# Attention steps without a loop, and one row-maximum matmul of 256 columns for two of 128

**Profile.** One profiled execution on the slowest core, in us unless ns is written; L12 is line 12 of the kernel. 1 busy time (PEld: TensorE's weight loads), 2 busy tenths in 40 slices (PEclk: granted clock), 3 DMA queues, 4 the chain that ended last, 5 costly groups with the idle time before them and its releaser, 6 DMA issues.

```text
span 1019.8 us, 18367 instructions
## 1 busy us (share of the span) xinstructions
PE 656.6 (64%) x5466; PEld 521.1 (51%) x5466; DVE 781.3 (77%) x2356; ACT 592.7 (58%) x868; POOL 562.6 (55%) x969
## 2 busy tenths in 40 slices
PE   2640367887777867958868859788972502956850
PEld 1320045665655645736646647567862501956740
DVE  5798899999799799889979979999647600656561
ACT  3541968678677767766777866876434100534441
POOL 2250465855836747648546655635136077577753
PEclk9785558989987969979879778789995555979895
DMA  8131021121111111111211211112100025444310
GB/s 264 47 63 20 0 42 22 23 42 22 23 36 26 22 21 34 28 21 21 41 22 21 41 22 21 21 22 83 27 1 0 0 106 195 150 133 133 115 36 12
DMA packets 88053, 50.48 MB, mean 49 GB/s; under 512 B 69403, under 2 KB 82078, under 8 KB 87984
## 3 DMA queue, kind: packets, MB, share of 16 engines
q1 hardware_dynamic: 81968, 32.82, 14.3%
q0 software_dynamic: 6016, 16.92, 5.0%
HBM read 21.12 MB, written 12.35 MB: 33 GB/s over the span
## 4 chain that ended last, share of the span: by engine, by line
DVE 40%; PE 22%; issue 15%; POOL 11%; ACT 9%; DVEq 1%; DMA 1%; ACTq 0%; POOLq 0%; SPq 0%
DVE za L1435 12%; PE yps L816 9%; DVE za L1442 7%; DVE zb L1413 5%; PE tra L794 4%; DVE za L1449 3%; POOL out_x L651 3%; ACT za L1153 3%; POOL rows_d L637 3%; PE tra L790 2%; POOL zb L657 2%; PE score L717 1%; PE score L737 1%; POOL var L657 1%; ACT pt L1126 1%
## 5 line engine op out<-in xcount | busy, mean ns | idle before, releaser
L1435 DVE SCALAR_TENSOR_TENSOR za<-za,acb 128x256 f32<-128x256 f32 (+1 forms) x512 | 212.1, 479 | 2.9 <-ACT za L1119 2.9
L816 PE MATMUL yps<-pt,vone 128*72 128x128 f32 x1536 | 199.4, 286 | 0.0
L737 PE MATMUL score<-opd 32*128 32x128 f16 (+1 forms) x1024 | 87.7, 275 | 166.3 <-DVE mxs L1442 97.3
L816 PEld LDWEIGHTS yps<-pt,vone 128*72 128x72 f32 x1536 | 181.6, 151 | 6.6 <-issue 3.8
L1442 DVE CUSTOM_DVE_ANT_0 za<-score,za 128x256 f32<-128x256 f32 (+1 forms) x512 | 150.4, 354 | 21.4 <-DVE za L1435 19.5
L556 POOL CAST mterm<-mxs 128x4 bf16<-128x4 f32 (+1 forms) x96 | 48.2, 502 | 193.5 <-DVE mxs L1442 180.0
L737 PEld LDWEIGHTS score<-opd 32*128 32x128 f16 x1024 | 32.1, 98 | 221.6 <-DVE mxs L1442 110.1
L1413 DVE TENSOR_SCALAR zb<-score 128x1024 f32<-128x1024 f32 x96 | 113.1, 1218 | 29.3 <-issue 25.6
L794 PE MATMUL tra<-ident,za 128*128 128x128 f32 x768 | 134.0, 303 | 0.0
L1153 ACT ACTIVATE za<-zb 128x1024 f32<-128x1024 f32 x96 | 100.4, 1046 | 35.0 <-DVE zb L1413 34.8
L1126 ACT ACTIVATE pt<-tra 128x512 f32<-128x512 f32 x192 | 106.6, 595 | 15.0 <-PE tra L794 12.6
(11 more groups left out here) (213 smaller groups left out, 1205.2 us busy)
## 6 DMA issues: line engine op xcount, KB each, us to landing
rows_d<-za SPq DMA_DIRECT2D x1, 5280.0 KB, 21.3
za<-rows_d SPq DMA_DIRECT2D x10, 528.0 KB, 3.8
za<-in_w,zb POOLq DMA_INDIRECT x40, 3.8
out_x<-zb,za POOLq DMA_INDIRECT x40, 2.3
xin<-in_x SPq DMA_DIRECT2D x1, 512.0 KB, 5.0
opd<-stk SPq DMA_TRANSPOSE x32, 4.3
rows_d<-big,zb POOLq DMA_INDIRECT x32, 2.4
big<-in_wo SPq DMA_DIRECT2D x1, 256.0 KB
```

The source lines that it names most:

```text
L737: last = nc.tensor.matmul(bank2[:, col:col + width], opd[32 * r:32 * r + 32, par, kind, 0, tt, g, :], opd[32 * r:32 * r + 32, par, kind, 1 ...
L816: last = nc.tensor.matmul(yps[0:YW, col:col + P], vflat[:, par, t, first:first + YW], pt[:, k % 4, n * P:(n + 1) * P], start=(k == 0 and n ...
L1435: last = V.scalar_tensor_tensor(v, v, acb[:, par, tt * H + h:tt * H + h + 1], v, ALU.mult, ALU.mult)
```

**Timings so far.**

| what | value |
|---|---|
| time, median of 3 | 1024.26 us |
| profiled execution: time, span | 1021.7 us, 1019.8 us |
| granted TensorE clock, mean | 0.803 |
| busy over the span: DVE, PE, ACT, POOL | 781.3, 656.6, 592.7, 562.6 us |
| busy in 370 to 440 us: DVE, PE, ACT, POOL | 62.37, 58.10, 52.89, 46.16 of 70 us |
| L790 on PE: matmuls, busy | 768, 83.7 us |
| L1413 on DVE: instructions, idle before, of it released by "issue" | 96, 29.3 us, 25.6 us |
| instructions in all | 18367 |

**Reference program.**

```python
scores_euclid = jnp.einsum('bhtd,bhsd->bhts', q, k) / math.sqrt(D)
...
inner = -jnp.einsum('bhti,bhsi->bhts', q_hyp[..., :1], k_hyp[..., :1]) + jnp.einsum('bhtd,bhsd->bhts', q_hyp[..., 1:], k_hyp[..., 1:])
...
dist = jnp.arccosh(jnp.maximum(-inner, 1.0 + 1e-06))
scores_hyper = -(dist * dist) / curv_k
scores = (1.0 - alpha) * scores_euclid + alpha * scores_hyper
scores = jnp.where(causal[None, None], scores, -jnp.inf)
attn = jax.nn.softmax(scores, axis=-1) * spike_mask
y = jnp.einsum('bhts,bhsd->bhtd', attn, v)
```

**Patch.** The loop of the attention steps is unrolled in all engines that use it, so that the same instructions are executed with constant semaphore counts and addresses and no branch. In `turn`, the row-maximum matmuls of one half chunk are written per head and not per 128 columns. For the first row tile that is the same as before, four of 128 columns. For the second row tile it is two of 256 columns, in which the 128 moving columns of the maximum are read twice.

```diff
@@ steps @@
             step(0, 0, has_prev=False, has_two=False)
             step(1, 1, has_two=False)
-            step(2, 0)
-
-            with eng.Fori(0, (NB - 4) // 2) as i:
-                step(i * 2 + 3, 1)
-                step(i * 2 + 4, 0)
+            for s in range(2, NB - 1):
+                step(s, s % 2)
             step(NB - 1, 1, build=False)
             step(NB, 0, work=False, build=False)
@@ turn @@
-                    for n in range(4):
-                        head = j * len(quads) + n // (tt + 1)
-                        nc.tensor.matmul(tra[j][:, n * P:(n + 1) * P],
-                                         pick[nh][:, head:head + 1].broadcast_to([P, P]), mrow[:, c % 2, :],
+                    for n in range(len(quads)):
+                        head = j * len(quads) + n
+                        width = (tt + 1) * P
+                        nc.tensor.matmul(tra[j][:, n * width:(n + 1) * width].rearrange("p (t q) -> p t q", q=P),
+                                         pick[nh][:, head:head + 1].broadcast_to([P, P]),
+                                         mrow[:, c % 2, :].unsqueeze(1).broadcast_to([P, tt + 1, P]),
                                          start=(n == 0), stop=False)
```

**Predicted.** The prediction took VectorE to bound the attention steps. Removing six holes of 4.3 us, 25.6 us, from 1024.3 us gave 998.7, forecast as 999 us with a range of 986 to 1014 us.

**After the run.** The edit saved 2.8% of the run time.

The changed kernel took 995.25 us, the median of 4 runs (994.85 to 997.98), against 1024.51 us before in the same comparison (1022.58 to 1026.21). The ratio is 0.9721, with a 95% interval of 0.9696 to 0.9745: 29.3 us faster. The profiled execution has a span of 993.1 us, against 1019.8.

The account below looks back on a forecast made before the run.

Parts of the forecast that it names:

- What bounds the kernel: Attention steps, 370 to 440 us: VectorE bounds, busy 62.37 of 70 us; TensorE's scores wait 79.7 us for its row maxima.
- The sum: VectorE's floor instruction in the loop: six holes of 4.3 us each go, 25.6 us saved.
- a gap of 6.2 us: VectorE at the loop boundary, from 430.62 us to the floor at 436.84, of which 4.3 us on average is issue.
- The term left out: VectorE in the unrolled attention steps: its work was claimed to stay the same, with no saving given.
- the rest of each 6.2 us: VectorE's hole beyond the 4.3 us of issue: it could go too, which would make the saving 37 us.
- Part of it coming back: ScalarE and GpSimd use VectorE's hole to catch up, so part of the saving may return as waits on them.
- The matmul: TensorE's row-maximum matmuls: nearly nothing gained, since two of 256 columns and four of 128 both took 0.39 us.
- The feared way to a slower kernel: VectorE fetching straight-line code: 2.7 us in each of twelve steps, 32.4 us against 25.6 saved, ending at 1031 us.

**Why the prediction was right, and where its terms were off.**

The main cause is that VectorE, the engine that sets the pace of the attention steps, no longer returns to the head of a loop. Each of five returns had kept it idle for 4.82 to 5.28 us ahead of its next clamping instruction, 25.3 us in all. With VectorE's program alone written out, and the other engines in their loops, the kernel took 997.67 us, against 1026.75 before beside it (ratio 0.9724); the whole change took 995.25 us (ratio 0.9721), where 999 us were predicted. With the other three written out and VectorE in its loop it took 1020.96 us (ratio 0.9945).

- **What bounds the kernel.** The prediction took VectorE as the bound, from 62.37 busy us of 70. That held: the runs with one side written out show it, TensorE still waits 67.5 us in all for VectorE's row maxima, and VectorE is now busy for 67.51 of the same 70 us.
- **The sum.** It had six holes of 4.3 us at six returns, 25.6 us. The total is what the profile gives for that line's idle time, so it was near, but its parts were misread. Six rounds have five returns, and these five are 4.82 to 5.28 us each; the sixth wait in that row was 0.28 us, where the loop is entered. In the chain of waits around 430 us the prediction took the clamping instruction at 436.84 us for the first of the step, and so read a gap of 6.2 us. That was the second; the first stands at 435.70 us, 5.1 us behind the same start, and VectorE was idle for 4.82 us of it.
- **The term left out.** The prediction left the work behind a return at its old pace. But the multiplications that scale the squared logarithm were slow there: the first two groups of eight behind one return took 7.60 us where they take 6.51 now. The steps behind the five returns became 4.6 us shorter in sum. This, and not "the rest of each 6.2 us" that the prediction kept as a reserve, is the largest part of what the measured 29.3 us have over the predicted 25.6.
- **Part of it coming back.** The prediction feared waits on ScalarE and GpSimd, which used the hole to catch up. None came that the profile shows; only the clamping instruction's wait for TensorE's scores grew, from 2.2 to 5.1 us in all. GpSimd's catching up looks like a cost of its own, since it brought its subtractions beside VectorE's first multiplications. The Trainium skill, "SBUF — State Buffer", section "Who interferes with whom", states that a VectorE instruction with two SBUF inputs contends with a GpSimd instruction that reads SBUF. The trace fits it: eight such instructions took 5.42 us beside GpSimd's subtractions and 2.18 us in the next chunk without them. No run separated the two.
- **The matmul.** The prediction gave it nothing, since two matmuls of 256 columns and four of 128 both took 0.39 us. With the wide matmul alone the kernel took 1025.81 us, a ratio of 0.9993 (0.9978 to 1.0008), and the line's busy time went from 83.7 to 82.9 us.
- **The feared way to a slower kernel**, that straight-line code would have to be brought in at VectorE's cost in every step, did not happen. The clamping instruction's idle time in the changed kernel is 5.1 us, all behind TensorE's scores.

What the idle time at a return, the hole, is made of is visible before the change. In the kernel before, an instruction queue (q14) moved one packet in each of the two parts of the hole around 430 us. The DMA view for the first part (430.6 to 433.35 us) and the second (433.5 to 435.7 us), each with 40 slices and the queue's packets, MB and share:

```profile
DMA  0000000000000300000000000000000000000000
...
q14 instruction: 1, 0.01, 0.8%
```
```profile
DMA  0000000050000000000000000000000000000000
...
q14 instruction: 1, 0.01, 1.3%
```

At the other four returns each part has such a packet as well (one part has two), and behind each of the five holes a third one follows. Next to 2.73 and 2.16 us, the pieces of the branch at the loop's line (L437) on VectorE's sequencer are short in the chain of waits:

```profile
430.55 0.07 DVEq L437
430.62 2.73 issue
433.34 0.09 DVEq L437
```

The packets of this queue over the whole execution go with VectorE's returns. With all engines in the loop, and with VectorE's program alone written out:

```profile
q14 instruction: 48, 0.39, 0.1%
```
```profile
q14 instruction: 33, 0.27, 0.1%
```

With the other three written out and VectorE in its loop, and with all four written out:

```profile
q14 instruction: 58, 0.48, 0.1%
```
```profile
q14 instruction: 43, 0.35, 0.1%
```

Both pairs differ by 15 packets, three for each of five returns. So VectorE's program is brought in again at each return, one block after another, and the hole is taken for the time of that. The packets are shown; that the waiting is for them is read from where they lie and from these counts, as no run changed the fetch alone. The Trainium skill, "Runtime: NRT & Kernel Launch", section "Instruction fetch mechanics", states the rule: the next block is fetched ahead only in sequence, and a taken branch whose target isn't in the current window waits for its fetch. The trace agrees, with 4.82 to 5.28 us for each return on VectorE. The same section of the Trainium skill gives blocks of 16 KiB. Here the other instruction queue, q8, moves packets of that size (0.34 MB / 21), but those of the queue that goes with VectorE's returns are 0.39 MB / 48 = 8 KB, one in each part of the hole, and the measurement decides.

By the same rule of the Trainium skill straight-line code is fetched ahead, and the trace agrees: with VectorE's program written out the clamping instruction has no idle time for issue.

**What to carry to other kernels.**

Look for idle time that ends in "issue" ahead of one line, as many times as a loop returns. If it is on the engine that sets the pace, try to write out that engine's program. That alone gave all of the gain here, and a round of twice the length gave half of it. Count returns and not rounds, and look at the next instructions too, since another engine that ran on in the hole may meet them at its worst moment. Fewer matmuls of more columns, for the same columns, gave nothing.

**What the runs showed of the hardware.**

A return to the head of a loop kept VectorE idle for 4.82 to 5.28 us with a body of two steps, and for 5.27 and 6.44 us with four. With the slower work behind it, a return cost 6.3 us on average with two steps, and 7.75 and 9.2 us with four. That is far more than the branch pieces of 0.07 and 0.09 us, and more than GpSimd paid at the same place (0.4 us with two steps, up to 3.7 us with four). At each return the instruction queue moved three packets of 8 KB which it did not move with VectorE's program written out. Running inside the loop cost nothing: 37.28 us for a step in it, 37.0 to 37.6 us for most steps outside.
